# Last stage, attention part: gathers between norm scales and marks, scatters in pairs behind adds, positions one mix sooner

## Chip, cores and metric

One core of one Trainium2 chip runs the whole kernel as one program. The metric is the device time of a run in microseconds, the median of three runs. TensorE is called PE in the profile, VectorE DVE, ScalarE ACT, GpSimd POOL and SyncE SP.

## What is computed

A network of four parts over 8192 tokens (8 batches of 1024 in the kernel) of width 256, with a residual and a layer norm behind each part:

```python
x = L0_attn_x                                     # 8 x 1024 x 256
x = _layernorm(x + _L0_attn_ref(x, ...))          # linear attention, 32 heads
x = _layernorm(x + _L0_ffn_ref(x, ...))           # 7 experts, each takes up to 1024 tokens, top 2
x = _layernorm(x + _L1_attn_ref(x, ...))          # softmax attention inside a batch
x = _layernorm(x + _L1_ffn_ref(x, ...))           # top 2 of 8 experts in the better of 2 groups, and a shared one
```

The change lies where the third part is computed. There a batch needs, before its attention, the sum of its rows and of two expert results for each token, and the norm of that sum; and behind its attention the norm again, the routing of its tokens for the fourth part, and a place for each token in an order sorted by group of experts.

## The kernel before

Three stages follow one another. `stage_a` computes the first part and the routing of the second, `stage_b` the experts of the second, `stage_c` the third and fourth parts. In `stage_c` a loop over 8 batches does the attention, then 16 units of 512 sorted tokens go through the fourth part. Products of f32 are made of three matmuls, with operands split into a high and a low part: ScalarE copies the high part out of PSUM, VectorE subtracts it to get the low part.

For each engine the order of its work is a list written out by `tensor_order`, `scalar_order` and `vector_order` (lines 1395 to 1495); GpSimd and SyncE have theirs in plain code. An engine takes its work strictly in this order and waits on semaphores. `FULL` and `FREE` hold, for each fill of a PSUM bank, the semaphore's value when it is full or free.

TensorE takes for tile j of batch b: the scores of tile j+2, the transposes (`turn`) of the exponentials of tile j+1, the product with the values (`mix`) of tile j. Toward the end of a batch it transposes the next batch's rows (`x2T`) and makes their `q` and `v`. VectorE takes for the same step: the maximum over the scores of tile j+2 (`max`, line 2191), the shift of the exponentials (`shift`), the low part of `turn` j+1 (line 2118) and the division and sum of `mix` j (line 2210) with its statistics (line 2212). Between them stand, for the next batch n = b+1, the statistics of its rows: `stats2` 0 and 1 behind mix 1, 2 to 4 behind mix 2, 5 and 6 ahead of the maximum of tile 5, 7 behind mix 3, followed by `ln2`, the 16 small steps of `norm_scale`. ScalarE takes the exponential (`exp`, line 2043), the high part of `turn`, and for the next batch `weigh` (line 2061), which multiplies gathered rows by their gates, and `norm_x2` (line 1999).

GpSimd's round for batch b is:

- `add_bias(b)` (line 1845), waits until the rows of the batch have been transposed
- `scale_rows(b - 1)`, 15 small steps for the norm of the former batch, waits for its last statistics
- `mark_rows(b - 2)`, marks and counts for the sorted order, 8 steps of marks and 9 running sums, ends with the cast `c_seen_b` (line 1929)
- eight times `add_results(b + 1, t)` (lines 1862 and 1864), which sums the two gathered and weighed results onto the row; behind each of the first four `gather(b + 1, t + 4)`
- `scatter(b - 2)`, eight indirect DMAs (line 1939) of 128 rows each to `sorted_rows`, at the places in `position`
- `gather(b + 2, t)` for t = 0 to 3, two indirect DMAs each (line 1854), one for each of a token's two experts; four buffers go round

`position` is made by `pos`: TensorE counts the marks across partitions with two small matmuls (waits for `mark_rows`), VectorE adds the result into place (line 2306, waits until the former batch's scatters have landed). SyncE loads the slots and gates of batch b + 2 once the adds of batch b + 1 are done (lines 1703, 1704), and 1 MB of rows of batch b + 2 (line 1714) once the scatters from the same buffer have landed.

Of the kernel before, what the change touches and what calls it, by code (L numbers as in the profile page):

```python
# [36 lines left out]
TILES = SEQ // P  # L37
CH = C // P
HALF = SEQ // 2
HTILES = HALF // P  # L40
# [1284 lines left out]
def stage_c(nc, d, ident, weights, slots, gates, x_first, x_second, x_third, late, results_stored, wqk_raw, wqk_in):  # L1325
# [11 lines left out]
    LAST = BATCHES - 1  # L1337
# [5 lines left out]
    GATHER, RELU_RING, RING, BUFFERS = 4, 2, 4, 4  # L1343
# [11 lines left out]
    EARLY_POST, LATE_POST = LAST, LAST + 1  # L1355
# [41 lines left out]
    def tensor_order():  # L1397
        units = [("x2T", 0, 0), ("q", 0, 0), ("q", 0, 1), ("x2T", 0, 1), ("q", 0, 2), ("q", 0, 3), ("score", 0, 0),
                 ("v", 0, 0), ("score", 0, 1), ("v", 0, 1), ("v", 0, 2), ("v", 0, 3), ("turn", 0, 0)]
        for b in range(BATCHES):  # L1400
            n = b + 1
            for j in range(TILES - 3):
                units += [("score", b, j + 2), ("turn", b, j + 1), ("mix", b, j)]
                if j == (1 if b == LAST else 2) and b > 1:
                    units.append(("pos", b - 2))
            if b < LAST:
                units += [("score", b, 7), ("turn", b, 6), ("x2T", n, 0), ("mix", b, 5), ("x2T", n, 1), ("q", n, 0), ("q", n, 1),
                          ("turn", b, 7), ("mix", b, 6), ("score", n, 0), ("q", n, 2), ("q", n, 3),
                          ("mix", b, 7), ("v", n, 0), ("score", n, 1), ("v", n, 1), ("v", n, 2), ("v", n, 3), ("turn", n, 0)]
            else:  # L1410
                units += [("score", b, 7), ("turn", b, 6), ("mix", b, 5), ("turn", b, 7), ("mix", b, 6), ("pos", b - 1), ("x3T", 0), ("mix", b, 7)]
        for u in range(UNITS):
            ups = [("up", u, k) for k in range(UPS)]
            units += ups[0:2] + ([("out", u - 1)] if u else []) + ups[2:4] + ([] if u else [("scoreT", 0)]) + [("latent", u)] + ups[4:UPS] + experts_of(u)
        return units + [("out", UNITS - 1)]
# [42 lines left out]
    def vector_order():  # L1458
        def beginning(n):
            return [("v", n, 0), ("shift", n, 0), ("max", n, 1), ("shift", n, 1), ("v", n, 1), ("v", n, 2), ("v", n, 3), ("turn", n, 0)]  # L1460

        units = [("q", 0, 0), ("q", 0, 1), ("x2T", 0, 1), ("max", 0, 0), ("q", 0, 2), ("q", 0, 3), ("factor", 1)] + beginning(0)
        for b in range(BATCHES):
            n, p = b + 1, b - 1
            stats = [("stats2", n, t) for t in range(TILES)] if b < LAST else [None] * TILES
            route = [[(kind, p)] if b else [] for kind in ("logits", "route_a", "route_b", "route_c")]
            ready = [("pos", b - 2)] if b > 1 else []
            if b < LAST:
                before = [[], [], [], stats[5:7], []]
                between = [route[0], stats[0:2], ready + stats[2:5], stats[7:8] + [("ln2", n)], []]  # L1470
            else:
                before = [[], route[1], route[2], route[3], []]
                between = [route[0], ready, [], [], []]
            for j in range(TILES - 3):
                units += before[j] + [("max", b, j + 2), ("shift", b, j + 2), ("turn", b, j + 1), ("mix", b, j)] + between[j]
            if b < LAST:
                units += [("max", b, 7), ("shift", b, 7), ("turn", b, 6), ("x2T", n, 0), ("mix", b, 5), ("x2T", n, 1), ("q", n, 0), ("q", n, 1)] + route[1] + \
                         [("turn", b, 7), ("mix", b, 6)] + route[2] + ([("factor", n + 1)] if n < LAST else []) + \
                         [("max", n, 0), ("q", n, 2), ("q", n, 3), ("mix", b, 7)] + route[3] + beginning(n)
            else:  # L1480
                units += [("max", b, 7), ("shift", b, 7), ("logits", EARLY_POST), ("turn", b, 6), ("mix", b, 5), ("turn", b, 7), ("route_a", EARLY_POST),
                          ("mix", b, 6), ("pos", b - 1), ("x3T", 0), ("route_b", EARLY_POST), ("route_c", EARLY_POST), ("mix", b, 7)]
        for u in range(UNITS):
            ups = [("square", u, k) for k in range(UPS)]
            if u == 0:
                units += [("score_et", 0)] + ups[0:1] + [("ln3", LATE_POST)] + ups[1:3] + [("scoreT", 0), ("logits", LATE_POST)] + ups[3:4] + [("latent", 0)] + ups[4:5] + \
                         [("route_a", LATE_POST)] + ups[5:6] + [("route_b", LATE_POST)] + ups[6:7] + [("route_c", LATE_POST)] + ups[7:UPS]
            else:
                units += ups[0:3] + [("out", u - 1, 0), ("out", u - 1, 1)] + ups[3:4] + [("stats4", u - 1, 0), ("stats4", u - 1, 1)] + ups[4:5] + [("latent", u)] + \
                         [("stats4", u - 1, 2), ("stats4", u - 1, 3)] + ups[5:6] + ([("score_et", u + 1)] if u < UNITS - 1 else []) + ups[6:UPS] + [("ln4", u - 1)]  # L1490
            for k in range(picks(u) + 1):
                units += ([("scale", u, k)] if k < picks(u) else []) + ([("product", u, k - 1)] if k else [])
                if u == 0 and k == PICKS + 1:
                    units.append(("pos", LATE_POST))
                if 0 < u < UNITS - 1 and k in (4, 5):
                    units.append((("x3T", "scoreT")[k - 4], u + 1))
            units.append(("comb", u))
            if u == 0:
                units += [("x3T", 1), ("score_et", 1), ("scoreT", 1)]
        return [unit for unit in units if unit] + [("out", UNITS - 1, 0), ("out", UNITS - 1, 1)] + [("stats4", UNITS - 1, t) for t in range(HTILES)] + [("ln4", UNITS - 1)]  # L1500
# [47 lines left out]
    with ExitStack() as ctx:  # L1548
# [143 lines left out]
        def tiles_of(p):  # L1692
            b, t, end = POSTS[p]
            return x_of(b), slice(t, end), end - t, b % 2
# [112 lines left out]
        def _(pool):  # L1807
# [31 lines left out]
            def add_bias(b):  # L1839

                x2 = x_of(b)[:, :, 0:C]
                if b == 0:
                    pool.wait_ge(biases_in, 32)
                pool.wait_ge(v_full, FULL[("x2T", b, 1), CH - 1])
                pool.tensor_tensor(x2, x2, bias_v[:].unsqueeze(1).to_broadcast([P, TILES, C]), ALU.add).then_inc(bias_added, 1)
# [83 lines left out]
                chain.step(pool.tensor_copy(seen_b[:, 0:n + 1], seen[:, 0:n + 1]))  # L1929
                assert chain.start + chain.n == seen_by(p), chain.n  # L1930

            def scatter(p):

                rows, at, n, side = tiles_of(p)
                c = p if p < LAST else LAST
                pool.wait_ge(x3_done, sum(end - t for _, t, end in POSTS[:p + 1]) // HTILES)
                pool.wait_ge(v_free, FREE[("pos", p), 0])
                for t in range(n):
                    pool.indirect_dma_start(d["sorted"], bass.IndirectOffsetOnAxis(ap=position[:, t:t + 1], axis=0), rows[:, at.start + t, :], None,
                                            bounds_check=TOKENS - HALF - 1, oob_is_err=False).then_inc(sorted_stored[c % 2], 16)  # L1940

# [19 lines left out]
            gather_late(1)  # L1961
            add_bias(0)
            build_sort_consts()
            for t in range(GATHER):
                gather(1, t)
            for b in range(BATCHES):
                if b:
                    add_bias(b)
                    scale_rows(b - 1)
                if b > 1:  # L1970
                    mark_rows(b - 2)
                if b < LAST:
                    for t in range(TILES):
                        add_results(b + 1, t)
                        if t + GATHER < TILES:
                            gather(b + 1, t + GATHER)
                if b > 1:
                    scatter(b - 2)
                if b < LAST - 1:
                    for t in range(GATHER):  # L1980
                        gather(b + 2, t)
            scale_rows(EARLY_POST)
            mark_rows(LAST - 1)
            scatter(LAST - 1)
            for u in range(UNITS):
                for k in range(UPS + picks(u)):
                    split(u, k)
                    if u == 0 and k == UPS - 1:
                        mark_rows(LATE_POST)
                    if u == 0 and k == UPS + PICKS - 1:  # L1990
                        scatter(LATE_POST)
                if u:
                    store(u - 1)
            store(UNITS - 1)
# [577 lines left out]
```

## Time and profile before

| | |
|---|---|
| median of 3 timed runs | 1874.96 us (1873.49 to 1878.54) |
| span of the profiled execution | 1946.6 us, mean granted clock of TensorE 0.954 |
| TensorE busy | 1764.6 us, 91% of the span |
| VectorE busy | 1218.3 us, 63% |
| GpSimd busy | 1011.3 us, 52% |
| ScalarE busy | 872.1 us, 45% |
| DMA | 161.56 MB, mean 83 GB/s |

The profiled execution is one execution, recorded by the hardware. Its span is longer than the time of any timed run. Shares are means over stages with different limits, so they don't say what bounds a stretch; the chain of waits and the timeline of that stretch do. In a timeline the number in brackets is how long the engine was idle before the operation, and behind the arrow stands what released it: "issue" is time without a visible cause on the engine itself, "remote" a release that the trace can't assign.

### The profile page before, as it was taken

The page shows a single profiled execution, that of the slowest core. Times are in us where ns is not written, and L with a number is a line of the kernel's source. Part 1 is how long each engine was busy: PE and PEld are TensorE (multiplying, and loading weights), DVE is VectorE, ACT ScalarE, POOL GpSimd, SP SyncE. Part 2 cuts the span into 40 slices and gives each one's busy share as a digit, 9 for nine tenths or more (in the row PEclk, how much of TensorE's full clock was granted, in tenths as well). Part 3 has the DMA queues.
Part 4 walks back from the last instruction along what each step waited for, and adds up shares of the span by engine and source line. Part 5 has one row for each costly group of instructions (what it writes and reads, how often), then busy time and mean ns, then how long its engine had stood idle before and what let it go on. Part 6 is the DMA issues. An engine that isn't in the chain of part 4 may idle for free.

```text
span 1946.6 us, 32917 instructions
## 1 busy us (share of the span) xinstructions
PE 1764.6 (91%) x11380; PEld 1582.0 (81%) x11383; DVE 1218.3 (63%) x2981; ACT 872.1 (45%) x1642; POOL 1011.3 (52%) x1395
## 2 busy tenths in 40 slices
PE   7999995799999988989797897999799999999995
PEld 7988895588888977889696786988688888888884
DVE  5688887544444545567575565677657576666664
ACT  3444543433333515456454454554344444445452
POOL 4368788521111235455564736643656656656564
PEclk9999997899999989999898988999999999999998
DMA  3211312332222434110313314100252433334240
GB/s 104 104 66 65 124 51 88 121 97 87 86 86 86 135 74 157 28 44 18 73 34 55 79 16 84 23 24 27 90 167 88 132 98 107 125 89 142 78 147 22
DMA packets 102629, 161.56 MB, mean 83 GB/s; under 512 B 14956, under 2 KB 74820, under 8 KB 101348
## 3 DMA queue, kind: packets, MB, share of 16 engines
q1 hardware_dynamic: 87028, 116.86, 18.5%
q0 software_dynamic: 15472, 43.05, 8.8%
q8 instruction: 73, 1.20, 0.3%
q14 instruction: 56, 0.46, 0.1%
HBM read 123.31 MB, written 36.55 MB: 82 GB/s over the span
## 4 chain that ended last, share of the span: by engine, by line
PE 60%; DVE 6%; POOL 5%; issue 3%; another core or an unknown queue 3%; ACT 2%; DMA 1%; SPq 1%; POOLq 0%; DVEq 0%; ACTq 0%
PE c_ps L119 10%; PE c_ps L120 9%; PE c_ps L121 9%; PE b_ps L121 5%; PE b_ps L120 5%; PE b_ps L119 5%; PE c_ps L134 4%; PE c_ps L135 4%; PE c_ps L136 4%; PE c_ps L2436 1%; DVE c_neg_max L2191 1%; PE c_ps L2374 1%; POOL c_more_turned L1854 1%; DVE c_place L2118 1%
## 5 line engine op out<-in xcount | busy, mean ns | idle before, releaser
L1948 POOL TENSOR_TENSOR c_place<-c_shared_place,c_place 128x512 fp32r<-128x512 f32 x214 | 275.0, 1296 | 196.6 <-ACT c_place L2104 122.5
L119 PE MATMUL c_ps<-c_place 128*128 128x264 f32 (+1 forms) x520 | 159.6, 307 | 28.4 <-DVE c_place L2118 23.4
L1086 POOL DMA_INDIRECT b_xs<-x_rows,expert_tokens x56 | 57.3, 1024 | 200.8 <-PE b_ps L1277 180.8
L120 PE MATMUL c_ps<-c_place 128*128 128x264 f32 (+1 forms) x520 | 154.2, 297 | 0.0
L121 PE MATMUL c_ps<-c_place 128*128 128x264 f32 (+1 forms) x520 | 153.7, 296 | 0.2 <-issue 0.2
L135 PE MATMUL c_ps<-c_downT_lo,c_place 128*128 128x256 f32 x512 | 143.5, 280 | 0.0
L134 PE MATMUL c_ps<-c_downT_hi,c_place 128*128 128x256 f32 x512 | 143.1, 280 | 0.1
L136 PE MATMUL c_ps<-c_downT_hi,c_place 128*128 128x256 f32 x512 | 143.1, 279 | 0.0
L2333 DVE SCALAR_TENSOR_TENSOR c_shared_place<-c_ps,c_shared_place 128x512 f32<-128x512 f32 x128 | 87.8, 686 | 78.9 <-ACT c_shared_place L2094 78.9
L119 PEld LDWEIGHTS c_ps<-c_place 128*128 128x128 f32 x520 | 105.3, 203 | 31.4 <-DVE c_place L2118 25.5
L121 PE MATMUL b_ps<-b_wout_hi,b_hT_lo 128*128 128x256 f32 x448 | 126.9, 283 | 3.5 <-issue 3.5
L120 PE MATMUL b_ps<-b_wout_lo,b_hT_hi 128*128 128x256 f32 x448 | 126.8, 283 | 1.7 <-issue 1.7
L119 PE MATMUL b_ps<-b_wout_hi,b_hT_hi 128*128 128x256 f32 x448 | 127.3, 284 | 0.2
L2104 ACT ACTIVATE c_place<-c_shared_place 128x512 fp32r<-128x512 f32 x86 | 54.0, 630 | 158.0 <-DVE c_shared_place L2346 158.0
L2003 ACT ACTIVATE c_place<-c_ps 128x512 fp32r<-128x512 f32 x128 | 69.0, 590 | 110.5 <-PE c_ps L2436 46.4
L2094 ACT ACTIVATE c_shared_place<-c_ps 128x512 f32<-128x512 f32 x128 | 76.7, 599 | 92.7 <-PE c_ps L121 71.2
L2191 DVE TENSOR_REDUCE c_neg_max<-c_ps 128x1 f32<-128x1024 f32 x64 | 78.1, 1220 | 52.7 <-PE c_ps L121 38.1
L1229 DVE SCALAR_TENSOR_TENSOR b_hT_lo<-b_ps,b_hT_hi 128x512 fp32r<-128x512 f32 x112 | 76.0, 688 | 51.0 <-ACT b_hT_hi L1137 49.7
L120 PEld LDWEIGHTS c_ps<-c_place 128*128 128x128 f32 x520 | 105.4, 203 | 0.8 <-issue 0.5
L121 PEld LDWEIGHTS c_ps<-c_place 128*128 128x128 f32 x520 | 104.8, 201 | 0.0
L119 PE MATMUL c_ps<-c_x3T_hi,c_upT_hi 128*128 128x512 f32 x256 | 101.9, 398 | 1.5 <-DVE c_shared_place L2333 1.5
L120 PE MATMUL c_ps<-c_x3T_lo,c_upT_hi 128*128 128x512 f32 x256 | 101.8, 397 | 0.0
(552 smaller groups left out, 6165.1 us busy)
## 6 DMA issues: line engine op xcount, KB each, us to landing
c_turned<-score_rows SPq DMA_DIRECT2D x7, 1280.0 KB
b_win_raw<-xT SPq DMA_DIRECT2D x8, 1024.0 KB, 6.4
a_x_rows<-x SPq DMA_DIRECT2D x8, 1024.0 KB, 5.3
x_rows<-a_x SPq DMA_DIRECT2D x8, 1024.0 KB, 4.5
b_win_raw<-w_in SPq DMA_DIRECT2D x7, 1024.0 KB, 5.4
b_wout_raw<-w_out SPq DMA_DIRECT2D x7, 1024.0 KB, 5.9
c_turned<-score_rows SPq DMA_DIRECT2D x9, 768.0 KB
expert_results<-b_results SPq DMA_DIRECT2D x13, 512.0 KB
```

The lines of the kernel that those rows point to most:

```text
L119: pe.matmul(out, lh, rh, start=(j == 0), stop=False)
L120: pe.matmul(out, lh, rl, start=False, stop=False)
L121: last = pe.matmul(out, ll, rh, start=False, stop=(j == len(terms) - 1))
L134: pe.matmul(out, lh, rh, start=(start and j == 0), stop=False)
L135: pe.matmul(out, lh, rl, start=False, stop=False)
L136: last = pe.matmul(out, ll, rh, start=False, stop=(stop and j == len(terms) - 1))
L1229: v.scalar_tensor_tensor(hT_lo[:, h, k, :], ps[:, bank, :], 0.0, f32(hT_hi[:, h, k, :]), ALU.max, ALU.subtract).then_inc(bank_free, 1)
L1948: pool.tensor_tensor(hid_lo[:, at, :], square[:, n % RING, :], f32(hid_hi[:, at, :]), ALU.subtract).then_inc(hid_split, 1)
L2003: act.activation(out, bank_of((unit, g)), func, **kw).then_inc(hi_done, 1)
L2094: act.activation(relu[:, m % RELU_RING, :], bank_of((("up", u, k), 0)), ACT.Relu).then_inc(relu_up, 1)
L2191: v.tensor_reduce(neg_max[:, j:j + 1], ps[:, bank:bank + 2, :].rearrange("p a n -> p (a n)"), AX.X, ALU.max, negate=True).then_inc(max_fou ...
L2333: v.scalar_tensor_tensor(square[:, n % RING, :], bank_of((("up", u, k), 0)), 0.0, relu[:, m % RELU_RING, :], ALU.max, ALU.mult).then_inc(h ...
```

## The change

Three things are moved in the attention part of the last stage; no operation is added or left out.

- GpSimd's gathers 0 to 3 for batch b + 1 no longer stand at the end of the round before. Gather 0 stands behind the bias, gather 1 between `scale_rows` and `mark_rows`, gathers 2 and 3 between `mark_rows` and the first add.
- The eight scatters no longer stand together behind the adds, but two each behind adds 4, 5, 6 and 7.
- `pos` stands behind mix 1 instead of mix 2, on TensorE and VectorE, for the batches before the last; for the last it already did.

```diff
@@ tensor_order
-                if j == (1 if b == LAST else 2) and b > 1:
+                if j == 1 and b > 1:
                     units.append(("pos", b - 2))
@@ vector_order
-                between = [route[0], stats[0:2], ready + stats[2:5], stats[7:8] + [("ln2", n)], []]
+                between = [route[0], ready + stats[0:2], stats[2:5], stats[7:8] + [("ln2", n)], []]
@@ gpsimd
-            def scatter(p):
+            def scatter(p, start, end):
...
-                for t in range(n):
+                for t in range(start, end):
...
-            for t in range(GATHER):
-                gather(1, t)
             for b in range(BATCHES):
+                n = b + 1
                 if b:
                     add_bias(b)
+                if b < LAST:
+                    gather(n, 0)
+                if b:
                     scale_rows(b - 1)
+                if b < LAST:
+                    gather(n, 1)
                 if b > 1:
                     mark_rows(b - 2)
                 if b < LAST:
-                    for t in range(TILES):
-                        add_results(b + 1, t)
+                    for t in range(2, GATHER):
+                        gather(n, t)
+                for t in range(TILES):
+                    if b < LAST:
+                        add_results(n, t)
                         if t + GATHER < TILES:
-                            gather(b + 1, t + GATHER)
-                if b > 1:
-                    scatter(b - 2)
-                if b < LAST - 1:
-                    for t in range(GATHER):
-                        gather(b + 2, t)
+                            gather(n, t + GATHER)
+                    if b > 1 and t >= HTILES:
+                        scatter(b - 2, 2 * (t - HTILES), 2 * (t - HTILES) + 2)
```

The two other calls of `scatter`, behind the loop, still issue all their tiles at once.

## Rows read from the trace of the kernel before

**Rows 1.** Page of the profile: the chain that ended last, by engine.

```profile
PE 60%; DVE 6%; POOL 5%; issue 3%; another core or an unknown queue 3%; ACT 2%; DMA 1%; SPq 1%; POOLq 0%; DVEq 0%; ACTq 0%
```

**Rows 2.** Chain that ended last, attention part: start us, us, piece; transposes of tile 7.

```profile
810.53 0.87 PE c_ps L2436 x8
...
883.51 0.87 PE c_ps L2436 x8
...
1050.40 0.87 PE c_ps L2436 x8
...
1217.88 0.87 PE c_ps L2436 x8
...
1289.63 0.87 PE c_ps L2436 x8
```

**Rows 3.** Timeline of VectorE: start us, us, operation, idle before; batches 0 and 3.

```profile
796.19 0.49 DVE L2210 SCALAR_TENSOR_TENSOR c_pre<-c_ps,c_row_inv,c_pre 128x264 f32<-128x264 f32 x1 [2.05 <-PE c_ps L2436]
...
799.09 1.23 DVE L2191 TENSOR_REDUCE c_neg_max<-c_ps 128x1 f32<-128x1024 f32 x1 [1.95 <-remote]
...
1038.91 0.49 DVE L2210 SCALAR_TENSOR_TENSOR c_x_fourth<-c_ps,c_row_inv,c_x_fourth 128x264 f32<-128x264 f32 x1 [14.15 <-remote]
```

**Rows 4.** Windows: length, then busy PE, PEld, DVE, ACT, POOL, clock, DMA share, GB/s.

```profile
803.00:805.00 2.00, 2.00 (x11) 2.00 (x10) 0.65 (x2) 1.80 (x4) 0.00 (x0) 0.50 0.00 0
...
1033.00:1035.00 2.00, 0.00 (x0) 0.00 (x0) 0.00 (x0) 0.00 (x0) 1.70 (x2) 0.50 1.20 161
```

**Rows 5.** Timeline of TensorE in batch 0, ahead of the stall and behind it.

```profile
789.09 0.28 PE L121 MATMUL c_ps<-c_place 128*128 128x264 f32 x1
789.21 0.28 PE L119 MATMUL c_ps<-c_place 128*128 128x264 f32 x1
...
801.74 0.42 PE L120 MATMUL c_ps<-c_place 128*128 128x264 f32 x1
801.96 0.42 PE L121 MATMUL c_ps<-c_place 128*128 128x264 f32 x1
```

**Rows 6.** Timeline of GpSimd in batch 4, its round from scales to gathers.

```profile
1063.64 0.21 POOL L1875 TENSOR_TENSOR c_pool_tmp<-c_stats 128x8 f32<-128x8 f32 x1 [11.68 <-DVE c_stats L2212]
...
1068.75 0.25 POOL L1901 TENSOR_TENSOR b_win_raw<-b_win_raw 128x24 f32<-128x24 f32 x1
...
1073.36 0.20 POOL L1929 CAST c_seen_b<-c_seen 128x9 bf16<-128x9 f32 x1
1074.35 0.74 POOL L1862 TENSOR_TENSOR c_shared_place<-c_shared_place 128x256 f32<-128x256 f32 x1 [0.78 <-ACT c_shared_place L2061]
...
1093.42 0.75 POOL L1862 TENSOR_TENSOR c_shared_place<-c_shared_place 128x256 f32<-128x256 f32 x1
...
1099.52 1.03 POOL L1939 DMA_INDIRECT sorted_rows<-b_win_raw,c_position  x1 [0.20 <-issue]
...
1109.82 1.04 POOL L1854 DMA_INDIRECT c_shared_place<-expert_results,c_slots  x1 [0.30 <-issue]
...
1119.02 1.00 POOL L1854 DMA_INDIRECT c_more_turned<-expert_results,c_slots  x1 [0.30 <-issue]
```

**Rows 7.** Timeline of all engines in batch 4, around the maxima of tiles 5 and 6.

```profile
1097.95 0.43 DVE L2220 BATCH_NORM_STATS2 c_pre_stats<-b_wout_raw 128x6 f32<-128x256 f32 x1 [1.08 <-POOL b_wout_raw L1864]
...
1098.30 1.21 DVE L2191 TENSOR_REDUCE c_neg_max<-c_ps 128x1 f32<-128x1024 f32 x1
...
1100.87 0.19 ACT L2043 ACTIVATION_READ_ACCUMULATOR c_shared_place<-c_ps,c_shift_s 128x1 f32 x1
...
1101.69 1.04 PE L2436 MATMUL c_ps<-ident,c_shared_place 128*128 128x128 f32 x8
...
1105.43 1.22 DVE L2191 TENSOR_REDUCE c_neg_max<-c_ps 128x1 f32<-128x1024 f32 x1
```

**Rows 8.** DMA queues from 1015 to 1045 us: packets, MB, share of 16 engines.

```profile
q0 software_dynamic: 768, 2.16, 44.4%
...
q8 instruction: 1, 0.02, 0.2%
```

More of the change, by code:

```diff
@@ L1930, in count_lower @@
                 assert chain.start + chain.n == seen_by(p), chain.n
-            def scatter(p):
-                rows, at, n, side = tiles_of(p)
+            def scatter(p, start, end):
+                rows, at, _, side = tiles_of(p)
                 c = p if p < LAST else LAST
-                pool.wait_ge(x3_done, sum(end - t for _, t, end in POSTS[:p + 1]) // HTILES)
+                pool.wait_ge(x3_done, sum(stop - t for _, t, stop in POSTS[:p + 1]) // HTILES)
                 pool.wait_ge(v_free, FREE[("pos", p), 0])
-                for t in range(n):
+                for t in range(start, end):
                     pool.indirect_dma_start(d["sorted"], bass.IndirectOffsetOnAxis(ap=position[:, t:t + 1], axis=0), rows[:, at.start + t, :], None,
@@ L1972, in _ @@
                 if b < LAST:
-                    for t in range(TILES):
-                        add_results(b + 1, t)
-                        if t + GATHER < TILES:
-                            gather(b + 1, t + GATHER)
-                if b > 1:
-                    scatter(b - 2)
-                if b < LAST - 1:
-                    for t in range(GATHER):
-                        gather(b + 2, t)
+                    for t in range(2, GATHER):
[3 more added lines that the diff above has]
+                        add_results(n, t)
+                        if t + GATHER < TILES:
+                            gather(n, t + GATHER)
+                    if b > 1 and t >= HTILES:
+                        scatter(b - 2, 2 * (t - HTILES), 2 * (t - HTILES) + 2)
             scale_rows(EARLY_POST)
             mark_rows(LAST - 1)
-            scatter(LAST - 1)
+            scatter(LAST - 1, 0, TILES)
             for u in range(UNITS):
@@ L1990, in _ @@
                     if u == 0 and k == UPS + PICKS - 1:
-                        scatter(LATE_POST)
+                        scatter(LATE_POST, 0, HTILES)
                 if u:
```

## Prediction

> **What bounds the kernel now.** The page first: the chain that ended last lies on TensorE for 60% of the span, and 3% of it on nothing that the trace can name [rows 1]. The change touches only the attention part of the last stage, so I read that part batch by batch from the chain of waits. Its pieces `c_ps L2436 x8` that stand at the same place of every batch (the transposes of tile 7) give the periods [rows 2]: batch 1 takes 883.51 - 810.53 = 72.98 us, batches 2 to 5 together 1217.88 - 883.51 = 334.37, so 83.6 each, batch 6 71.75. What do 2 to 5 have more? Near its end VectorE waits in each of them for "remote", a release that can't be assigned: 1.95 us in batch 0, just behind a wait of 2.05 on transposes that its operation doesn't read, and 14.15 us in one piece in batch 3 [rows 3]. In the middle of it, from 1033 to 1035 us, TensorE, VectorE and ScalarE all record nothing and only GpSimd works, at a DMA share of 1.20 [rows 4]. It lies over the eight scatters, the 1 MB load of x1 and the eight gathers at the end of GpSimd's round. So the first look says: burst, and the change takes the gathers out of it.
>
> **How far to believe that stall.** The span is 1946.6 us, the median of the timed runs 1874.96: the profiled execution is 71.6 us longer than what is timed. Adding up the unexplained part: a batch without the stall takes 72.98 less the 4.0 of stall and less the half clock behind it. That loss is the spacing of the matmuls, 0.22 us at 801.7, where 0.50 of the clock is granted, against 0.12 at 789.1, for the 24 products of one mix: 24 x 0.10 = 2.4 [rows 4, 5]. So 66.6 us, and batches 0 and 1 are some 6.4 too long, 2 to 5 together 334.4 - 266.4 = 68.0, batch 6 5.2: 86 us in all. I know of no other piece in the trace that could hold the 71.6. So I take it that most of the stall belongs to the recorded execution, and that the timed runs hold at most 86 - 71.6 = 14 us of it. Then there is little for the change to remove.
>
> **The change, part by part.** All offsets are for batch 4, from its transposes at 1050.40 [rows 2].
> GpSimd now [rows 6]: scales of the norm start at +13.24 (they wait for the statistics of the last mix), 5.1 us; marks from +18.35 to +23.2 (1073.56), 4.8 us; adds of the next batch from +23.95, four rounds with two gathers each in 19.07 us (4.77 a round), then four adds alone in 6.10 (1.5 each), to +49.1; eight scatters in 10.30 (1.29 each); eight gather DMAs in 9.20 + 1.0 = 10.2 (1.30 each).
> After: gather 0 (two DMAs) goes into the idle time behind the bias, free. Gather 1 stands between scales and marks: +2.6. Gathers 2 and 3 stand between marks and adds: +5.2. The scales can't start earlier, so the first add starts at 13.24 + 5.1 + 2.6 + 4.8 + 5.2 + 0.3 (the gap before a first DMA) = +31.2 instead of +23.95: 7.3 late. The four rounds with gathers keep their length. Behind add 4 and add 5 now stand two scatters each, 2 x 2.6 = 5.2 us, so add 6 ends 7.3 + 5.2 = 12.5 us later than now, add 7 15.1 later.
> Who waits for that: VectorE takes statistics of rows 5 and 6 before the maximum of tile 5, and those of row 7 with the 16 steps of norm scale before the maximum of tile 6. The trace has it as the tightest place already: statistics 6 at 1097.95, waiting for GpSimd's add, then the maximum at 1098.30, the exponentials' sum done at 1100.87 + 0.19 = 1101.06, and TensorE's transposes of tile 5 at 1101.69 [rows 7]. So there are 0.6 us to spare. The delay that reaches TensorE is 12.5 - 0.6 = 11.9 us. Add 7 is covered: it ends 15.1 late, at +64.2, and VectorE comes to its statistics 3.8 us after the maximum of tile 5 at 60.4, also at +64.2.
> Behind a gap of that length the clock is at half: in batch 0, 4 us of gap were followed by the 0.22 us spacing [rows 5]. It costs between 0 (VectorE's chain of 7.13 us from maximum 5 to 6 covers it [rows 7]) and 2.4; I take 1.8, as the tiles are TensorE's bound. So 13.7 us for each of batches 2 to 6, 68.5 in all. Batch 7 has no adds and stays.
> Batch 1 has no marks of its own and no scatters, and its first add waits for ScalarE at the same +23.9; there the six gather DMAs behind the scales end at 13.24 + 5.1 + 0.3 + 7.8 = +26.5: 2.6 late, less 0.6 to spare: some 1.9 us.
> Positions one mix sooner: TensorE and VectorE come to them at about +36; the marks end at 23.2 + 2.6 = +25.8, the former scatters ended in the batch before. So no wait, and none of its cost appears: two small matmuls and one 0.15 us operation moved. It is needed, since the first scatter now stands at +51. Cost 0; it would be the wait itself if the marks came 10 us later.
> The load of x1 on SyncE's queue waits for the scatters, whose last one ends at +66.8 instead of +59.4 [rows 6], and moves with it. It is read by ScalarE only in the next batch's beginning; 7 us later in a batch 13.7 longer costs nothing. ScalarE's weighing of row 7 waits for its gather, 7.3 later, and holds the copy of tile 4: hidden behind the 12.5 on VectorE.
> Taken away: eight gathers behind the scatters. Worth up to 17 us a batch where the stall is real (83.6 - 66.6), 0 where it isn't. From the 14 us that the timed runs may hold I give back 5.
> Sum: 1874.96 + 68.5 + 1.9 - 5 = 1940. In the profiled execution, where the stall does exist, the span would be 1946.6 with the terms of the first rival, some 1957.
>
> **A rule beside it.** In the window of 30 us around the stall the instruction queue moved one packet of 0.02 MB, with 0.2% of the DMA engines, while the gathers and scatters took 44.4% [rows 8]. The Trainium skill, Runtime: NRT & Kernel Launch, section Instruction fetch mechanics, says that each engine streams its instructions in 16 KiB blocks by a DMA queue of its own; if such a block stood behind the gathers, the stall would be in every execution, profiled or not. The row shows fetches of the expected size, but that single packet says nothing of how long it queued. By that rule the time goes to the first or second rival; by my reading of the 71.6 us it doesn't.
>
> **Rivals.**
> First: the stall is in the timed runs too, and the scatters and the load alone leave what batch 6 shows (it has eight scatters and neither load nor gathers, 71.75 us). For it: engines with their operands ready don't run, which is no small thing to put on recording. Against: the 71.6 us. It gives: batches 0 and 1 -6.4 each, +1.9; batches 2 to 5 71.75 + 13.7 = 85.45 instead of 83.6, +7.4; batch 6 +13.7: +10 us, 1885.
> Second, on the other side: the stall is real and goes wholly, since the scatters are spread in pairs and nothing follows them. Batches 2 to 5 then take 66.6 + 13.7 = 80.3, 3.3 less each, -13; batch 6 +8.5; batches 0 and 1 -12.8 + 1.9: -16 us, 1859. It decides as soon as more than 13.7 us a batch are won back from the 17.
> Third: the added work on GpSimd doesn't reach TensorE, because the statistics aren't what the maximum waits for. Then only a few us move and it stays near 1875. Against it is the wait of VectorE on GpSimd's add ahead of the maximum [rows 7].
>
> **How the numbers follow.** Forecast 0.68, first rival 0.16, second 0.09, third 0.03, 0.04 for others. The likeliest case has a range of its own: with no clock loss and 14 given back 1874.96 + 5 x 11.9 + 1.9 - 14 = 1922, with 2.4 of clock loss and nothing given back 1948, and with some room for a second gap 1958. To hold 8 in 10 the whole range takes in the first rival: 1882 to 1958. A measurement of this kernel can tell 0.3% (5.6 us) from no change. Faster by more 0.10, within 0.05, slower 0.85.
>
> **What would show it.** Add 0 of each batch from 2 on starts at about +31 instead of +24, add 6 ends at about +60; VectorE's wait for GpSimd's adds before the statistics grows from 1 to some 12 us a batch, and TensorE has a gap of that length before the transposes of tile 5. "Remote" waits of VectorE at the batch ends fall from 14 to 2 or 3 us. If the timed runs gain although the profile shows that gap, my reading of the 71.6 us was wrong; if there is no gap, the chain over GpSimd was.

## The result, and the profile after

| | before | after |
|---|---|---|
| median of the timed runs | 1874.22 us (1866.23 to 1878.54) | 1932.49 us (1926.52 to 1932.97) |
| after / before | | 1.0317, interval 1.0294 to 1.034 |
| profiled execution's span | 1946.6 us | 1924.8 us |

The change costs 58.3 us. The two recorded spans say the opposite, 22 us less: the recording of before is the one that is longer than every timed run by some 70 us. The medians of the kernel before scatter too: timed again beside the experiments it took 1870.6 to 1871.2 us, against which the change costs 61 to 62 us.

The page of the changed kernel, its first lines, the chain by engine, and the group of the transposes (idle time ahead of them in the last column; lines from about 2000 on are numbered 4 higher than before):

```profile
span 1924.8 us, 32938 instructions
PE 1752.1 (91%) x11383; PEld 1574.2 (82%) x11383; DVE 1211.7 (63%) x2981; ACT 872.1 (45%) x1642; POOL 1013.1 (53%) x1395
...
PE 55%; POOL 12%; issue 5%; DVE 5%; ACT 3%; DMA 1%; SPq 1%; POOLq 0%; DVEq 0%; ACTq 0%
...
L2440 PE MATMUL c_ps<-ident,c_shared_place 128*128 128x128 f32 x512 | 71.4, 285 | 61.3 <-ACT c_shared_place L2047 61.3
```

GpSimd's share of the chain is 12% where it was 5% [rows 1]; TensorE's is 55% where it was 60%. The second recording of before, further down, has 6% and 54%: GpSimd's rise is the change's, TensorE's fall is not. TensorE stood idle for 61.3 us ahead of the transposes, waiting for exponentials. Where that comes from is seen in batch 4, first on GpSimd (start us, us, operation, idle before):

```profile
1034.01 0.21 POOL L1875 TENSOR_TENSOR c_pool_tmp<-c_stats 128x8 f32<-128x8 f32 x1 [9.46 <-DVE c_stats L2216]
...
1039.68 1.09 POOL L1854 DMA_INDIRECT c_shared_place<-expert_results,c_slots  x1 [0.53 <-issue]
...
1047.45 1.13 POOL L1854 DMA_INDIRECT c_more_turned<-expert_results,c_slots  x1 [0.54 <-issue]
...
1052.51 0.74 POOL L1862 TENSOR_TENSOR c_shared_place<-c_shared_place 128x256 f32<-128x256 f32 x1
...
1071.12 0.74 POOL L1862 TENSOR_TENSOR c_shared_place<-c_shared_place 128x256 f32<-128x256 f32 x1
1072.82 1.03 POOL L1939 DMA_INDIRECT sorted_rows<-b_win_raw,c_position  x1 [0.16 <-issue]
...
1079.05 0.74 POOL L1862 TENSOR_TENSOR c_more_turned<-c_more_turned 128x256 f32<-128x256 f32 x1
```

These are the first instruction of the scales, gather 1, gathers 2 and 3, add 0, add 4, the first pair of scatters and add 6. Add 0 starts 18.5 us behind the scales; before it was 1074.35 - 1063.64 = 10.7 [rows 6]. Add 6 starts 45.0 us behind them. Then VectorE in the same batch:

```profile
1076.64 0.43 DVE L2224 BATCH_NORM_STATS2 c_pre_stats<-b_wout_raw 128x6 f32<-128x256 f32 x1 [3.52 <-POOL b_wout_raw L1864]
1080.62 0.43 DVE L2224 BATCH_NORM_STATS2 c_pre_stats<-b_wout_raw 128x6 f32<-128x256 f32 x1 [3.55 <-POOL b_wout_raw L1864]
1080.96 1.21 DVE L2195 TENSOR_REDUCE c_neg_max<-c_ps 128x1 f32<-128x1024 f32 x1
```

ScalarE:

```profile
1082.53 1.11 ACT L2047 ACTIVATE c_shared_place<-c_ps,c_shift_s 128x1024 f32<-128x1024 f32 x1 [6.93 <-DVE c_shift_s L2200]
```

And TensorE:

```profile
1083.79 1.97 PE L2440 MATMUL c_ps<-ident,c_shared_place 128*128 128x128 f32 x8 [11.59 <-ACT c_shared_place L2047]
```

VectorE waits for the adds ahead of statistics 5 and 6, the maximum of tile 5 stands behind them, the exponentials behind that, and TensorE is idle for 11.59 us where it waited for nothing before [rows 7]. The windows of that stretch (length, busy PE, PEld, DVE, ACT, POOL, granted clock, DMA share, GB/s):

```profile
1068.00:1071.00 3.00, 3.00 (x21) 2.72 (x20) 0.43 (x1) 0.91 (x2) 1.92 (x2) 1.00 0.24 41
1073.00:1083.00 10.00, 0.00 (x0) 0.00 (x0) 2.83 (x6) 2.35 (x5) 8.59 (x10) 0.61 0.20 71
1084.00:1088.00 4.00, 4.00 (x20) 4.00 (x20) 3.49 (x18) 2.66 (x6) 2.45 (x3) 0.50 0.27 78
1090.00:1094.00 4.00, 4.00 (x25) 3.44 (x25) 2.92 (x6) 3.50 (x8) 0.00 (x0) 1.00 0.70 241
```

TensorE does nothing for 10 us, comes back at half clock (1.2 GHz), and is at 2.4 GHz again by 1090. In the gap GpSimd is busy for 8.59 of 10 us, VectorE for 2.83 and ScalarE for 2.35.

### The profile page after: what moved, and what is told of

Read it like the earlier page. It is cut to its first block, busy times and chain, and to the rows that moved or that the text cites. A ratio compares the mean times of both kernels' runs of the same rounds, so it can differ in the third digit from the quotient of the medians.

```text
span 1924.8 us, 32938 instructions
## 1 busy us (share of the span) xinstructions
PE 1752.1 (91%) x11383; PEld 1574.2 (82%) x11383; DVE 1211.7 (63%) x2981; ACT 872.1 (45%) x1642; POOL 1013.1 (53%) x1395
## 4 chain that ended last, share of the span: by engine, by line
PE 55%; POOL 12%; issue 5%; DVE 5%; ACT 3%; DMA 1%; SPq 1%; POOLq 0%; DVEq 0%; ACTq 0%
PE c_ps L119 8%; PE c_ps L120 7%; PE c_ps L121 7%; PE b_ps L119 5%; PE b_ps L120 5%; PE b_ps L121 5%; PE c_ps L134 4%; PE c_ps L135 4%; PE c_ps L136 4%; POOL c_more_turned L1854 3%; POOL c_shared_place L1854 2%; PE c_ps L2440 1%; POOL c_shared_place L1862 1%; POOL sorted_rows L1939 1%; PE c_ps L2378 1%
## 5 line engine op out<-in xcount | busy, mean ns | idle before, releaser
L119 PE MATMUL c_ps<-c_place 128*128 128x264 f32 (+1 forms) x520 | 156.0, 300 | 7.9 <-DVE c_place L2148 3.6
L120 PE MATMUL c_ps<-c_place 128*128 128x264 f32 (+1 forms) x520 | 151.1, 291 | 0.0
L121 PE MATMUL c_ps<-c_place 128*128 128x264 f32 (+1 forms) x520 | 150.5, 289 | 0.0
L2440 PE MATMUL c_ps<-ident,c_shared_place 128*128 128x128 f32 x512 | 71.4, 285 | 61.3 <-ACT c_shared_place L2047 61.3
L2440 PEld LDWEIGHTS c_ps<-ident,c_shared_place 128*128 128x128 f32 x512 | 62.1, 147 | 71.5 <-ACT c_shared_place L2047 64.5
L119 PEld LDWEIGHTS c_ps<-c_place 128*128 128x128 f32 x520 | 102.3, 197 | 10.1 <-DVE c_place L2122 4.8
L2047 ACT ACTIVATE c_shared_place<-c_ps,c_shift_s 128x1024 f32<-128x1024 f32 x64 | 71.4, 1116 | 75.4 <-DVE c_shift_s L2200 74.3
L120 PEld LDWEIGHTS c_ps<-c_place 128*128 128x128 f32 x520 | 102.0, 196 | 0.3
```

The costliest lines, as they stand in the source:

```text
L119: pe.matmul(out, lh, rh, start=(j == 0), stop=False)
L120: pe.matmul(out, lh, rl, start=False, stop=False)
L121: last = pe.matmul(out, ll, rh, start=False, stop=(j == len(terms) - 1))
L2440: last = pe.transpose(out[:, bass.ts(t, P)], prob[:, j % 2, bass.ts(4 * g + t, P)], ident[:])
```

## The experiments

Experiments are compared by the periods of their batches in us: the distance between two starts of GpSimd's scales (line 1875), of which the profile has one for each batch. All recordings but the first of before lie within 8 us of their timed medians, so their batches can be added up. How far to trust a difference of medians is seen in `pairs_only` and `all_pairs`: every period agrees within 0.05 us and the spans are 1884.8 and 1884.4, yet the timed medians, of 4 and 6 runs, lie 6 us apart. Where the two disagree, the periods say more.

| period of batch | 1 | 2 | 3 | 4 | 5 | 6 | timed median |
|---|---|---|---|---|---|---|---|
| before, recorded again | 68.46 | 71.38 | 70.87 | 71.10 | 71.96 | 67.92 | 1871.45 |
| after | 70.85 | 81.42 | 81.73 | 81.84 | 82.62 | 81.54 | 1932.49 |
| gathers_only | 70.85 | 76.98 | 76.25 | 77.42 | 78.45 | 76.24 | 1905.84 |
| pairs_only | 68.49 | 73.53 | 74.65 | 73.56 | 74.68 | 74.18 | 1889.45 |
| pos_back | 70.88 | 82.04 | 82.10 | 82.03 | 82.69 | 81.63 | 1928.70 |
| all_behind_bias | 68.47 | 68.47 | 68.45 | 68.71 | 69.58 | 68.44 | 1858.79 |
| bias_halves | 68.51 | 71.55 | 71.09 | 71.05 | 72.17 | 67.96 | 1872.79 |
| bias_column | 68.53 | 68.49 | 68.43 | 68.69 | 69.55 | 68.47 | 1860.90 |
| all_pairs | 68.47 | 73.48 | 74.66 | 73.51 | 74.64 | 74.23 | 1883.43 |
| after_column | 70.83 | 81.41 | 81.75 | 81.83 | 82.63 | 81.53 | 1928.26 |
| stats_late | 70.43 | 79.69 | 79.12 | 78.81 | 81.11 | 79.02 | 1918.80 |

**Was the stall real?** `before_again` is the kernel before, unchanged.

> The kernel before, unchanged, for a second recording. My theory: the waits of 10 to 14 us of VectorE for a release that can't be assigned, near the end of batches 2 to 5, belong to the one execution whose span was 1946.6 us, and an execution of about 1874 us has none or nearly none of them: batch periods of some 67 us instead of 83.6, no window in which TensorE, VectorE and ScalarE all stand still. The rival: the stall is there in every execution, the periods of batches 2 to 5 are 80 us or more, and the difference of 71.6 us lies in other stages.

Measured 1871.45 us, span 1869.7, and not one "remote" wait on any engine's list of waits; the recording of before had these (VectorE's waits: us in total, times, longest):

```profile
DVE c_x_fourth L2210 <- remote: 15.4, 2, 14.2
DVE c_neg_max L2191 <- remote: 14.5, 6, 3.4
DVE b_win_raw L2210 <- remote: 14.3, 2, 11.4
DVE c_pre L2210 <- remote: 11.3, 1, 11.3
DVE b_wout_raw L2210 <- remote: 10.0, 1, 10.0
```

So the stall [rows 3, 4] belonged to that one execution. Batches 2 to 5 take 71.3 us instead of 83.6, not the 67 that were expected. They are still 3.4 us longer than batch 6, and that remainder turned out to matter. The chain of this undisturbed recording:

```profile
PE 54%; DVE 10%; POOL 6%; ACT 5%; issue 3%; DMA 1%; SPq 1%; POOLq 0%; DVEq 0%; ACTq 0%
```

**Which part costs what?** Three kernels with one part each, or without one. `gathers_only` moves the gathers as the change does, and scatters together behind add 7 (positions behind mix 2, as in `pairs_only`):

```diff
 # against the changed kernel
-                    if b > 1 and t >= HTILES:
-                        scatter(b - 2, 2 * (t - HTILES), 2 * (t - HTILES) + 2)
+                if b > 1:
+                    scatter(b - 2, 0, TILES)
```

> Only the gathers are moved (gather 0 behind the bias, 1 between scales and marks, 2 and 3 ahead of the first add); scatters stay together behind the adds and positions behind mix 2. Theory: the first add comes 7.3 us late, 0.6 to spare, so 6.7 us a batch for batches 2 to 6 and some 1.9 for batch 1: +35 us without a loss by the clock, +44 with 1.8 us a batch of it: 1910 to 1918. Rival (what costs is the scatters between the adds): 1875 to 1880.

`pairs_only` has the pairs of scatters, and the gathers at the round's end:

```diff
 # against the kernel before
-                if b < LAST:
-                    for t in range(TILES):
-                        add_results(b + 1, t)
+                for t in range(TILES):
+                    if b < LAST:
+                        add_results(n, t)
                         ...
-                if b > 1:
-                    scatter(b - 2)
+                    if b > 1 and t >= HTILES:
+                        scatter(b - 2, 2 * (t - HTILES), 2 * (t - HTILES) + 2)
```

> Only the scatters are moved, in pairs behind adds 4 to 7; gathers 0 to 3 of the next round stay at the end of the round, positions behind mix 2. Theory: add 6 comes 5.2 us late, 0.6 to spare: 4.6 us a batch for batches 2 to 6, +23 us, with the clock up to +32: 1897 to 1906. Rival (adds 6 and 7 have cover, the gathers cost all): 1875 to 1880.

`pos_back` is the changed kernel with positions behind mix 2 again:

```diff
 # against the changed kernel
-                if j == 1 and b > 1:
+                if j == (1 if b == LAST else 2) and b > 1:
-                between = [route[0], ready + stats[0:2], stats[2:5], ...
+                between = [route[0], stats[0:2], ready + stats[2:5], ...
```

> The changed kernel with positions counted behind mix 2 again, as before; gathers and scatters as changed. Theory: positions have cost nothing, the time is that of the changed kernel within 0.3%: 1927 to 1938. Rival: the earlier place made VectorE or TensorE wait for marks or landed scatters, and the time falls by several us a batch, to 1900 or less.

Measured: gathers 1905.84 (ratio 1.018, interval 1.0154 to 1.0205), pairs 1889.45 (1.010, 1.0079 to 1.012), the change with positions back 1928.70 (1.0306, 1.0288 to 1.0323; the interval overlaps that of the change). Positions cost nothing; with them back the six periods are together 1.4 us longer. Against 1871.24 us of before in these runs the two parts are 34.6 and 18.2 us. Both lie below what was expected, 1910 to 1918 and 1897 to 1906. Batch 6 fits to a tenth or two: + 8.3, + 6.3 and, both together, + 13.6 us, where the prediction's terms make 8.5 (two pairs' 5.2 taken off), 6.4 and 13.7. Batches 2 to 5 rise by less: 5.4 to 6.5, 2.1 to 3.8, and 10.0 to 10.9. In the kernel before these four hold something that goes with either part.

**What do batches 2 to 5 lose?** The undisturbed recording of before shows it in batch 3 (GpSimd's bias and VectorE beside it):

```profile
1001.09 4.23 POOL L1845 TENSOR_TENSOR c_pre<-c_pre,c_bias_v 128x2048 f32<-128x2048 f32 x1
1001.67 3.72 DVE L2249 TENSOR_SCALAR c_expd<-c_expd 128x64 f32<-128x64 f32 x1
```

A small VectorE operation that starts beside the bias takes 3.72 us and ends 0.07 us behind it. TensorE then waits for VectorE:

```profile
1014.53 0.40 PE L119 MATMUL c_ps<-c_wv_hi,c_turned 128*128 128x274 f32 x1 [1.71 <-DVE c_place L2120]
```

Scatters and gathers in a row bring GpSimd to its bias that late; after the change it is there early, and the same operation comes behind it:

```profile
1099.66 4.21 POOL L1845 TENSOR_TENSOR b_wout_raw<-b_wout_raw,c_bias_v 128x2048 f32<-128x2048 f32 x1 [12.76 <-PE c_ps L2378]
...
1100.19 0.43 DVE L2216 BATCH_NORM_STATS2 c_stats<-c_pre 128x6 f32<-128x256 f32 x1
...
1104.03 0.22 DVE L2253 TENSOR_SCALAR c_expd<-c_expd 128x64 f32<-128x64 f32 x1
```

Four kernels were made to separate this from other explanations. `all_behind_bias` puts the four gathers into GpSimd's idle time behind the bias; the rest is as before.

```diff
 # against the kernel before
-            for t in range(GATHER):
-                gather(1, t)
             for b in range(BATCHES):
                 if b:
                     add_bias(b)
+                if b < LAST:
+                    for t in range(GATHER):
+                        gather(b + 1, t)
+                if b:
                     scale_rows(b - 1)
                 ...
-                if b < LAST - 1:
-                    for t in range(GATHER):
-                        gather(b + 2, t)
```

> The kernel before, with one move: the four gathers of a batch stand behind its add_bias and ahead of scale_rows, where GpSimd idles for 11 us in the kernel before (from 1005.3 to 1016.4 us in its undisturbed recording); scatters together behind the last add, positions behind mix 2 as before. My theory: the adds keep their time (4 x 1.3 = 5.2 us of gathers fit in the 11 us), so TensorE waits for nothing new; and as GpSimd reaches add_bias about 5 us earlier, the bias no longer runs beside VectorE's c_expd instruction, which takes 3.7 us there instead of 0.2. The 3.4 us that batches 2 to 5 lose against batch 6 in the kernel before go: 4 x 3.4 = 13.6 us less, about 1858 us. Rival A: that stretch is not what those 3.4 us come from, the time is that of before, 1870 to 1874 us. Rival B: gathers that start 5 us later deliver late, add 0 or a later add waits for a transfer, slower than 1880 us.

Measured 1858.79 us, ratio 0.9943 (0.9922 to 0.9964): faster than both kernels. Batches 1 to 6 now take 68.4 to 69.6 us, add 0 still starts 10.7 us behind the scales, and the pair of rows reads:

```profile
996.88 4.22 POOL L1845 TENSOR_TENSOR c_pre<-c_pre,c_bias_v 128x2048 f32<-128x2048 f32 x1 [6.71 <-PE c_ps L2374]
...
1001.25 0.23 DVE L2249 TENSOR_SCALAR c_expd<-c_expd 128x64 f32<-128x64 f32 x1
```

`bias_halves` is the kernel before with the bias in two instructions.

```diff
-                pool.tensor_tensor(x2, x2, ... [P, TILES, C] ...).then_inc(bias_added, 1)
+                pool.tensor_tensor(x2[:, 0:HTILES], ... [P, HTILES, C] ...)
+                pool.tensor_tensor(x2[:, HTILES:TILES], ... [P, HTILES, C] ...).then_inc(bias_added, 1)
```

> The kernel before with add_bias as two instructions of 128x1024 in place of one of 128x2048, nothing else. Theory: VectorE's 128x64 instruction on c_expd stands still until the GpSimd instruction beside it ends (3.72 us, ending where the 4.23 us bias ends). With halves of about 2.1 us it ends with the first half, so it takes about 1.6 us, or it has a chance to slip in between. If the loss of 3.4 us a batch is this stall, up to 2.1 us a batch come back, 4 x 2.1 = 8 us: 1863 to 1868 us. Rival A: the second half holds it as well (3.7 us stays), the time is that of before. Rival B: the VectorE instruction falls to 2 us or less and the time stays at 1870 to 1874 us: then the stall is hidden and the 3.4 us come from something else.

Measured 1872.79 us, ratio 1.0007 (0.9992 to 1.0022), and the hoped for gap between the halves was not used:

```profile
1000.94 2.22 POOL L1845 TENSOR_TENSOR c_pre<-c_pre,c_bias_v 128x1024 f32<-128x1024 f32 x1
1001.48 3.88 DVE L2250 TENSOR_SCALAR c_expd<-c_expd 128x64 f32<-128x64 f32 x1
1003.10 2.21 POOL L1846 TENSOR_TENSOR c_pre<-c_pre,c_bias_v 128x1024 f32<-128x1024 f32 x1
```

VectorE is held through both, to 1005.36 us, where the second ends at 1005.31. That is rival A: the theory that the operation ends with the first half was wrong.

`bias_column` leaves out the cause itself: the bias is added to one column of 256.

```diff
+                x2 = x2[:, :, 0:1] if b else x2
-                pool.tensor_tensor(x2, x2, ... [P, TILES, C] ...)
+                pool.tensor_tensor(x2, x2, ... [P, TILES, 1 if b else C] ...)
```

> The kernel before with add_bias of batches 1 to 7 on one column of 256 (128x8 elements, about 0.2 us in place of 4.23 us); the rest of the bias addition is left out. Every order, wait and DMA stays. Theory: the collision with VectorE is gone wholly, its c_expd instruction takes 0.2 us, and batches 2 to 5 take the time of batch 6 (about 68 us instead of 71.3): 1856 to 1860 us. GpSimd's 4.23 us themselves are worth nothing, since it idles for 11 us behind them. Rival: batches 2 to 5 stay at 71 us, the time at 1868 to 1874 us, and the difference of the batches comes from the gathers or their transfers at the round's end.

Measured 1860.90 us, ratio 0.9947 (0.9929 to 0.9965), 9.7 us less than before; the upper end of the theory's range was 1860. VectorE's operation takes 0.18 us. The gathers and scatters are where they were, so neither they nor their transfers cost the 2.4 to 2.9 us a batch that are gone. TensorE's wait for VectorE shown above stands in four batches with 6.8 us in all; how the rest of the 10.1 us reaches TensorE isn't shown. Batch 6 rose by 0.55 us, so the others fell by less than the 3.4 us that lay between them and it.

`all_pairs` takes `all_behind_bias` and gives it the change's pairs of scatters; the question is whether pairs cost in batches 2 to 5 what they cost in batch 6.

> As all_behind_bias (all four gathers of a batch behind add_bias, positions behind mix 2), but with the scatters of the change, in pairs behind adds 4 to 7. Theory: two pairs ahead of add 6 cost 5.2 us of GpSimd and 1.2 us of clock, 6.3 us a batch, in every batch alike; that batches 2 to 5 rose by only 2.4 to 3.8 us with pairs alone, and batch 6 by 6.3, was because the kernel before loses 3 us in batches 2 to 5 to its late bias, and pairs alone does not. Batches 2 to 6 should now all take 68.5 + 6.3 = 74.8 us: 1858.8 + 5 x 6.3 = 1890 us. Rival: pairs cost about 3 us in batches 2 to 5 for a reason of their own, then those take 71.5 us and the time is 1858.8 + 4 x 3 + 6.3 = 1877 us.

Measured 1883.43 us, ratio 1.0076 (1.0058 to 1.0094), 24.6 above `all_behind_bias`, midway between the theory's 31 and the rival's 18, so the median alone decides nothing. By batch the rise is 5.0, 6.2, 4.8, 5.1 and 5.8 us: 5.4 in the mean, not 6.3, and not 3. The batches agree with those of `pairs_only` within 0.05 us, though the gathers stand elsewhere. So with the bias out of the way pairs cost in batches 2 to 5 nearly what they do in batch 6; why the batches alternate between 73.5 and 74.7 isn't explained.

`after_column` is the same cut of the bias in the changed kernel.

> The changed kernel with add_bias of batches 1 to 7 on one column of 256 (0.2 us in place of 4.23 us); the rest of the bias addition is left out. It is the counterpart of bias_column. Theory: in the changed kernel the bias runs while VectorE has no instruction that it holds, and GpSimd waits behind it anyhow, but gather 0 and with it scale_rows could come no earlier, as they wait for VectorE's statistics: the time stays at 1928 to 1933 us. Against bias_column (1860.9 us) that makes 68 to 72 us, which is the sum of the prediction without what it gave back (5 x 13.7 + 1.9 = 70.4 us). Rival: the shorter bias lets the gathers and adds come earlier and the changed kernel gains as much as the one before, 10 us: 1922 us, and the difference stays 61 us.

Measured 1928.26 us (ratio 1.0305, 1.0283 to 1.0326); every period is within 0.02 us of the change's. In batch 4 VectorE's operation starts 4.37 us behind the start of the bias in either kernel (1104.03 - 1099.66 and 1110.08 - 1105.71), whether the bias takes 4.21 or 0.20 us: in the changed kernel it isn't held, it comes just too late to meet the bias. What the short bias wins in the kernel before (9.7 us) it doesn't win here: the changed kernel doesn't have the collision. Without it in either, the change costs 1928.26 - 1860.90 = 67.4 us, just under the 68 to 72 that were expected.

**How does a late add reach TensorE?** `stats_late` is the changed kernel with VectorE's statistics 5 and 6 behind mix 3, and 7 with the norm's scales behind mix 4.

```diff
 # against the changed kernel
-                before = [[], [], [], stats[5:7], []]
-                between = [..., stats[2:5], stats[7:8] + [("ln2", n)], []]
+                before = [[], [], [], [], []]
+                between = [..., stats[2:5], stats[5:7], stats[7:8] + [("ln2", n)]]
```

> The changed kernel with VectorE's order altered: statistics 5 and 6 stand behind mix 3 in place of ahead of max 5, and statistics 7 with the scales of ln2 behind mix 4. GpSimd's order is that of the changed kernel, its adds come as late. Theory: the late adds reach TensorE only because max 5 is queued behind statistics 6 on VectorE. Then about one round of score, turn and mix (7.1 us between max 5 and max 6) stands ahead of the wait, TensorE's gap of 11.6 us a batch falls to about 4.5 us, and with the clock about 7 to 9 us a batch come back: 1932 - 6 x 7 = 1890 us or somewhat less. Rival: the delay reaches TensorE in another way (the adds' or scatters' traffic, ScalarE's gate scalings ahead of its exponentials), and the time stays at 1920 to 1935 us.

Measured 1918.80 us (ratio 1.0257, 1.0228 to 1.0286): 13.7 us better, not 42, and nearer to the rival's 1920 to 1935 than to the theory's 1890. The six periods are 11.8 us shorter. The waits of TensorE (us in total, times, longest us) tell why:

```profile
PE c_ps L2440 <- ACT c_shared_place L2047: 24.5, 5, 6.1
...
PE c_ps L2378 <- ACT c_x_fourth L2003: 7.1, 2, 3.7
PE c_ps L2378 <- ACT b_wout_raw L2003: 7.0, 2, 4.2
PE c_ps L2378 <- ACT c_pre L2003: 6.5, 2, 3.9
PE c_ps L2378 <- ACT b_win_raw L2003: 6.1, 2, 3.2
```

and the same lines of the changed kernel:

```profile
PE c_ps L2440 <- ACT c_shared_place L2047: 61.3, 7, 13.0
PE c_ps L2378 <- ACT c_pre L2003: 2.1, 1, 2.1
...
PE c_ps L2378 <- ACT b_win_raw L2003: 0.9, 1, 0.9
PE c_ps L2378 <- ACT b_wout_raw L2003: 0.9, 1, 0.9
```

Nothing but VectorE's order was changed, and the wait on exponentials fell by 36.8 us. So that order is a path by which the adds arrive, against the rival; what is left of this wait, 24.5 us, was not taken apart. But 26.7 us now stand ahead of the transposes of the next batch's rows (3.9 before), which need the norm of those very rows. Together 51.2 instead of 65.2, 14.0 less, as timed. The theory had counted only the first reader of the late adds.

## Why the prediction was right, and where it was off

**The stall.** Its first judgement, that the stall belongs to the recorded execution, decided the size, and `before_again` bears it out. The two rivals that took the stall as real gave 1885 and 1859 us, a rise of 10 and a gain of 16. The Trainium skill, Runtime: NRT & Kernel Launch, section Instruction fetch mechanics, says that each engine's instructions come in blocks of 16 KiB over a DMA queue of its own. As the prediction read that rule, the stall was to be in every execution; the same code, recorded again, runs without it. What stalled the one execution stays open.

**The delays on GpSimd.** Add 0 was put 7.3 us later, add 6 12.5. In batch 4 against the first recording of before they are 18.50 - 10.71 = 7.8 and 45.04 - 32.72 = 12.3. Against the second one they are 7.6 and 12.4 in batch 2, and 8.3 and 12.9 to 13.3 in batches 3 to 6, where its scales stand 0.5 us nearer to add 0, which waits for ScalarE. From the scales to add 6 of batch 6 are 32.45 us in `bias_column`, 39.99 in `gathers_only`, 37.49 in `pairs_only` and 45.07 in the changed kernel: the gathers' share is 7.5, the pairs' 5.0. Gather 0 is free: GpSimd still idles 9.46 us ahead of the scales. Add 7 is covered: its statistics at 1084.77 wait for nothing.

**The path to TensorE and the clock.** The gap was put at 11.9 us, it is 11.59; with the clock 13.7 a batch, and batch 6, which has no collision before or after, rose by 13.62. The other 2.0 us are what is left and were not measured apart; the half clock behind the gap is the likely cause, as the transposes there take 1.97 us instead of 1.04 [rows 7] at a granted clock of 0.50, and the prediction had bounded it at 2.4. Batch 1 rose by 2.39 where 1.9 was put. Positions cost nothing, as put, and neither ScalarE nor GpSimd has a wait on the load of x1. ScalarE's waits for gathered rows did grow, from 20.6 to 84.9 us in all; the prediction had called the one of row 7 hidden.

**The step that was off** is a term of the sum: "From the 14 us that the timed runs may hold I give back 5". By batch the change costs 2.39 in batch 1, 10.04 + 10.86 + 10.74 + 10.66 = 42.3 in batches 2 to 5 and 13.62 in batch 6: 58.3 us, which is the timed difference (to the tenth by luck: the medians of before in the later sets make it 61 to 62, the two undisturbed spans 55.1). Four times 13.7 would be 54.8, so 12.5 came back, not 5. This is also what was wrong in kind: those us were taken for a rest of the stall, and are a loss of their own, in all undisturbed executions. It is GpSimd's bias beside a VectorE operation, worth 10.1 us in batches 2 to 5 by `bias_column`; the remaining 2.3 are in the cost of a batch, which with the short bias in both kernels is 13.1 in batches 2 to 5 instead of 13.7. Choosing 5 within 0 to 14 had no row behind it, and that 12.5 lies below 14 is luck, for the bound was wrongly reasoned. Its sum of 86 us took an undisturbed batch to be 66.6; the second recording has 68.46 in batch 1, 70.87 to 71.96 in 2 to 5 and 67.92 in 6. So 22 of the 86 us are in every execution, and the collision's 10.1 are among them. And its "no other piece in the trace" was wrong: the bias of batch 0 starts at 736.48 us in the first recording and at 726.02 in the second, 10.5 us that lie ahead of the attention of batch 0. The prediction's forecast of the changed kernel's own recording, some 1957 us, assumed that the stall would come again. It didn't, and the span is 1924.8. Its "2 or 3 us" of remote waits are none, for the same reason.

**What holds VectorE.** The rows show that the 128x64 operation, which reads one operand in SBUF and writes to SBUF, ends with GpSimd's bias, and that two instructions of GpSimd back to back hold it as one does. The Trainium skill, SBUF — State Buffer, section SBUF: two separate sides, says that VectorE and GpSimd share one pair of SBUF ports as an exclusive lock: a GpSimd operation, or a VectorE operation in a perf mode that uses both of VectorE's ports or, against a GpSimd operation that reads SBUF, with two operands there, gets it for the whole instruction if it starts first, and the other fully blocks. The trace agrees on the blocking, with 3.72 us where the operation takes 0.22 alone; that the operation runs in such a mode is an inference, as no row names its mode. `bias_halves` adds that the end of one instruction doesn't let the waiting engine in when the next one stands ready (3.88 us). Not every VectorE operation is held: beside the bias of the changed kernel the statistics at 1100.19, which read one operand in SBUF too, take 0.43 us, as they do at 1076.64 without it.

## What to carry to other kernels

Where an engine that idles for part of each round feeds others, what counts is where in its round the idle time lies: the four gathers (10.4 us) cost nothing behind the bias (the periods of `all_behind_bias` are those of `bias_column`, whose gathers stand at the round's end, within 0.06 us), and three of them cost 8.3 us in batch 6 between scales and adds. Record the kernel before a second time when its span is longer than its timed runs by more than their scatter; taken at its word, the stall of this one gave 1885 or 1859 us, a sixth of the loss or a gain. And an engine off the critical path can cost time without any wait that names it: look for short operations that take many times their usual duration, and for what runs beside them.

## What the runs showed that was not expected

- One recorded execution held waits of up to 14.2 us that the trace can't assign, and was 77 us longer than the next recording of the same kernel; none of the eleven other recordings of this kernel and its variants has a span more than 6 us above its timed median.
- A VectorE operation of 0.22 us (128x64, SBUF to SBUF) takes 3.72 us when it starts beside a GpSimd addition of 128x2048, and 3.88 us beside two of 128x1024.
- Moving four gathers by one place, into idle time, is worth 0.6% of the kernel (1858.79 against 1870.64 us). The gathers themselves win nothing by it: the bias, now ahead of them, starts 52.3 us behind the former scales instead of 55.6 (996.88 - 944.62 against 1001.09 - 945.51) and misses VectorE.
